# Attention with 32 score products per unit instead of 64, and another order of the first rounds and the last one

**Profiler page.** How to read it: one execution, slowest core, us unless ns; L and a number is a source line. 1 busy time by engine, 2 the same in 40 slices (tenths; PEclk the granted TensorE clock), 3 DMA queues, 4 the chain that set the end, 5 groups by cost and what they waited for, 6 DMA issues and landing times.

```text
span 439.0 us, 21815 instructions
## 1 busy us (share of the span) xinstructions
PE 417.4 (95%) x8525; PEld 395.3 (90%) x8525; DVE 378.7 (86%) x1030; ACT 318.2 (72%) x721; POOL 274.9 (63%) x333
## 2 busy tenths in 40 slices
PE   8879989998999999999999999999999999999874
PEld 6679879898999999999999999999999999999763
DVE  4688889886899999999999999999999999999741
ACT  4544687774877777878787777787878777777662
POOL 3144566764567676776666767667676676776741
PEclk9999999996999999999999999999999999999886
DMA  7422221222222223232322222232322221112211
GB/s 226 173 64 64 52 76 53 56 73 73 66 75 69 74 60 97 73 97 73 90 66 63 81 65 73 73 97 73 97 73 60 83 65 51 34 52 53 53 48 48
DMA packets 40189, 32.86 MB, mean 75 GB/s; under 512 B 3471, under 2 KB 37470, under 8 KB 40158
## 3 DMA queue, kind: packets, MB, share of 16 engines
q1 hardware_dynamic: 40150, 32.43, 26.4%
q10 hardware_dynamic: 8, 0.00, 0.0%
HBM read 15.12 MB, written 8.39 MB: 54 GB/s over the span
## 4 chain that ended last, share of the span: by engine, by line
PE 88%; DVE 4%; issue 4%; ACT 2%; POOL 2%; POOLq 0%; ACTq 0%; DVEq 0%
PE proj L962 21%; PE av_ps L1022 14%; PE s_all L1010 12%; PE s_all L1001 11%; PE proj L986 10%; PE proj L1052 10%; PE proj L954 4%; PE proj L1035 3%; PE proj L1059 1%; DVE scores L795 1%; POOL scores L407 1%; PE proj L1111 1%; DVE score_max L805 1%; ACT h_half L557 1%; PE s_all L962 0%
## 5 line engine op out<-in xcount | busy, mean ns | idle before, releaser
L407 POOL TENSOR_TENSOR scores<-scores,score_max 128x512 f32<-128x512 f32 x128 | 133.6, 1044 | 57.0 <-DVE score_max L805 56.8
L795 DVE TENSOR_TENSOR scores<-s_all,mask_bias 128x512 f32<-128x512 f32 x128 | 84.8, 683 | 24.8 <-PE s_all L1001 20.0
L805 DVE TENSOR_REDUCE score_max<-scores 128x8 f32<-128x512 f32 x128 | 87.1, 681 | 2.2
L557 ACT ACTIVATE h_half<-proj,shift,gain 128x64 f32<-128x64 f32 x256 | 79.1, 415 | 4.4 <-PE proj L1035 2.4
L546 ACT ACTIVATE probs_T<-s_all 128x512 f32<-128x512 f32 x128 | 69.7, 599 | 3.8 <-PE s_all L1010 3.4
L1022 PEld LDWEIGHTS av_ps<-v_blocks,probs_T 128*64 128x64 f32 x2048 | 64.3, 140 | 7.4 <-issue 7.3
L1010 PE MATMUL s_all<-ident,scores 128*128 128x128 f32 x512 | 68.0, 276 | 3.0 <-DVE scores L795 2.2
L1022 PE MATMUL av_ps<-v_blocks,probs_T 128*64 128x34 f32 x2048 | 68.4, 227 | 1.5 <-issue 1.4
L1010 PEld LDWEIGHTS s_all<-ident,scores 128*128 128x128 f32 x512 | 57.9, 142 | 4.2 <-POOL scores L407 4.2
L415 POOL TENSOR_TENSOR h_lo<-h_silu,h_hi 128x512 fp32r<-128x512 f32 x32 | 40.8, 1275 | 31.2 <-ACT h_hi L567 31.2
L400 POOL TENSOR_TENSOR ln_rstd<-ln_var,minus_half 128x2 f32<-128x2 f32 x32 | 23.5, 736 | 55.0 <-DVE ln_var L844 55.0
(11 more groups left out here) (101 smaller groups left out, 856.4 us busy)
## 6 DMA issues: line engine op xcount, KB each, us to landing
v_blocks<-v_stage SPq DMA_DIRECT2D x128, 68.0 KB, 2.1
x_all<-in_x SPq DMA_DIRECT2D x32, 256.0 KB, 3.8
out_dram<-x_all SPq DMA_DIRECT2D x32, 256.0 KB, 2.2
mask_bias<-in_mask_BxS_ff SPq DMA_DIRECT2D x16, 256.0 KB, 3.9
w_emb<-in_L_cond_emb_w SPq DMA_DIRECT2D x1, 1024.0 KB, 7.8
probs_T<-in_L_cond_q_w SPq DMA_DIRECT2D x1, 256.0 KB, 2.9
probs_T<-in_L_cond_k_w SPq DMA_DIRECT2D x1, 256.0 KB, 3.7
probs_T<-in_L_cond_v_w SPq DMA_DIRECT2D x1, 256.0 KB, 4.1
```

The costliest lines, as they stand in the source:

```text
L407: pool.tensor_tensor(scores[:, b, :, :], scores[:, b, :, :], score_max[:, b, :].rearrange("p (j o) -> p j o", o=1).broadcast_to((P, J, N)) ...
L557: last = nc.scalar.activation(h_half[:, c, b, :], y_ps[:, c * UT + b * N:c * UT + (b + 1) * N], ACT.Identity, scale=gain[:, c, bass.ds(u * ...
L795: nc.vector.tensor_tensor(scores[:, b, :, :].rearrange("p (x g) m -> p x g m", g=C), s_all[:, :].rearrange("p (x b g m) -> p b x g m", x=H ...
L805: nc.vector.tensor_reduce(score_max[:, b, :], scores[:, b, :, :], AX.X, ALU.max)\
```

**Starting point.**

| what | value |
|---|---|
| time, median of 3 | 438.29 us |
| the profiled execution: its time / its span | 440.77 us / 439.0 us |
| TensorE busy (PE) | 417.4 us, 95% |
| TensorE weight loads (PEld) | 395.3 us, 90% |
| VectorE busy (DVE) | 378.7 us, 86% |
| ScalarE busy (ACT) | 318.2 us, 72% |
| GpSimd busy (POOL) | 274.9 us, 63% |
| mean granted TensorE clock | 0.974 of 2.4 GHz |
| chain that ended last | PE 88%, of it the scores 11% (L1001) |

**Computes.**

```python
xn = layer_norm(x, norm_w, norm_b)
q = (xn @ q_w + q_b).reshape(B, T, H, -1)
k = (xn @ k_w + k_b).reshape(B, T, H, -1)
att = jnp.einsum('bnhl,bmhl->bnmh', q, k) + (1.0 - mask) * -1000000.0
att = jax.nn.softmax(att, axis=2)
v = ((xn @ v_w + v_b) * src_mask[:, :, None]).reshape(B, T, H, -1)
y = jnp.einsum('bnmh,bmhl->bnhl', att, v).reshape(B, T, D)
scale, shift = jnp.split((jax.nn.silu(emb) @ emb_w + emb_b)[:, None, :], 2, axis=2)
h = layer_norm(y, sb_norm_w, sb_norm_b) * (1.0 + scale) + shift
return x + jax.nn.silu(h) @ out_w + out_b
```

**Patch.** The operands of the scores change places: q is dense and loaded (`q_rows`, 64 columns), k lies in blocks and is streamed, both heads at once (`k_blocks`, 128 columns), so one product gives two heads of one sequence and a unit has 32. The columns of the q and k weights, the layout of the scores in PSUM, the mask and the probabilities follow. k takes q's place in the order and in the banks (VectorE now forms blocks of k, ScalarE copies q). Around it the order of the weight preparation and of the first rounds changes, `w_out` moves to another buffer, TensorE's loop begins at round 3 and takes all rounds up to 30, and the last round is written out anew, with the last unit in two halves of 128 tokens, buffers of its own, and the modulation of the last two units on VectorE.

```diff
-                for b in range(UB):
+                for t in range(NT):
                     for g in range(C):
                         for x in range(HG):
                             rows = slice(32 * x, 32 * x + 32)
-                            at = (b * C + g) * N
-                            for h2 in range(2):
+                            at = (t * C + g) * P
+                            for b2 in range(2):
+                                b = 2 * t + b2
                                 last = nc.tensor.matmul(
-                                    s_bank[x][64 * h2:64 * h2 + 64, at:at + N], q_blocks[rows, g * UB + b, h2, :],
-                                    k_rows[rows, g, b * N:(b + 1) * N], start=True, stop=True)
+                                    s_bank[x][64 * b2:64 * b2 + 64, at:at + P], q_rows[rows, g, b * N:(b + 1) * N],
+                                    k_blocks[rows, g * UB + b, :, :], start=True, stop=True)
...
@@ vector: scores out of PSUM
-                    scores[:, b, :, :].rearrange("p (x g) m -> p x g m", g=C),
-                    s_all[:, :].rearrange("p (x b g m) -> p b x g m", x=HG, b=UB, g=C)[:, b, :, :, :],
+                    scores[:, b, :, :].rearrange("p (x r) m -> p x r m", x=2),
+                    s_all[:, :].rearrange("p (x t r m) -> p t x r m", x=HG, t=NT, m=N)[:, b // 2, 2 * (b % 2):2 * (b % 2) + 2],
...
@@ scalar
-                    probs_T[:, b // 2, :, (b % 2) * N:(b % 2 + 1) * N],
-                    s_bank[b].rearrange("p (j n) -> p j n", j=J), ACT.Exp).then_inc(exp_done, 1)
+                    probs_T[:, b // 2, (b % 2) * 4:(b % 2 + 1) * 4, :],
+                    s_bank[b].rearrange("p (j n) -> p j n", j=4), ACT.Exp).then_inc(exp_done, 1)
...
+            scale_weights(K, 0)
+            scale_weights(K, 1)
             scale_weights(Q, 0)
+            norm_x(0)
+            round_weights(K)
             scale_weights(Q, 1)
-            scale_weights(K, 0)
-            norm_x(0)
-            scale_weights(K, 1)
             evacuate_zT(0)
             round_weights(Q)
-            round_weights(K)
+            scale_weights(V, 0)
+            scale_weights(V, 1)
             norm_x(1)
-            scale_weights(V, 0)
-            evacuate_k(0, first_proj[K])
-            scale_weights(V, 1)
             round_weights(V)
+            evacuate_q(0, first_proj[Q])
...
@@ scalar, the last round; norm_last, tanh_last, round_last take one half (t) of the last unit
+            modulate_h(LAST - 2)
+            tanh_h(LAST - 2)
+            exp_scores(LAST, 0)
...
+            exp_scores(LAST, 3)
+            norm_y(LAST - 1)
+            round_h(LAST - 2)
+            norm_last(0)
+            norm_last(1)
             tanh_h(LAST - 1)
-            norm_y(LAST)
+            tanh_last(0)
             round_h(LAST - 1)
-            modulate_h(LAST, proj[0])
-            tanh_h(LAST)
-            round_h(LAST)
+            tanh_last(1)
+            round_last(0)
+            round_last(1)
...
@@ vector, the last round
+            def modulate_last(t):
+                dve.wait_ge(last_yT_done, t + 1)
+                for c in range(C):
+                    for b2 in range(2):
+                        b = 2 * t + b2
+                        last = nc.vector.tensor_scalar(
+                            last_half[:, c, b * N:(b + 1) * N], last_yT[t][:, c, b2 * N:(b2 + 1) * N],
...
+            invert_sums(LAST - 1, 0)
...
+            norm_y_variance(LAST - 1)
+            silu_h(LAST - 2)
+            form_last_y(0)
+            add_residual(LAST - 3, proj[0])
+            form_last_y(1)
+            modulate_before_last()
+            modulate_last(0)
+            silu_h(LAST - 1)
+            modulate_last(1)
+            silu_last(0)
+            silu_last(1)
+            low_last(0)
+            low_last(1)
             add_residual(LAST - 2, proj[0])
-            silu_h(LAST - 1)
-            add_residual(LAST - 1)
-            silu_h(LAST)
-            add_residual(LAST, proj[0])
+            add_residual(LAST - 1, s_bank[2])
+            add_last_residual(0)
+            add_last_residual(1)
...
@@ tensor, first rounds, loop and last round
             iteration(0, 0)
             iteration(1, 1)
+            iteration(2, 0)
             pe.wait_ge(w_out_lo_ready, 1)
-            for u in range(2, LOOPED):
-                iteration(u, u % 2)
-            loop(pe, iteration)
-            for u in AFTER_LOOP:
-                iteration(u, u % 2)
-            attend(LAST, LAST % 2, 0)
-            attend(LAST, LAST % 2, 1)
+            loop(pe, iteration, PE_TURNS, PE_LOOPED)
...
+            score(LAST)
+            transpose_y(LAST - 2)
+            attend(LAST - 1, 1 - p, 0)
+            attend(LAST - 1, 1 - p, 1)
+            pe.wait_ge(v_staged, NU)
+            project_out(LAST - 3, proj[0])
+            transpose_scores(LAST, 0)
+            transpose_scores(LAST, 1)
+            attend(LAST, p, 0)
+            transpose_scores(LAST, 2)
+            transpose_scores(LAST, 3)
+            attend(LAST, p, 1)
+            pe.wait_ge(h_ready, LAST - 1)
             transpose_y(LAST - 1)
+            transpose_last_y(0)
+            transpose_last_y(1)
+            pe.wait_ge(result_ready, LAST - 1)
             project_out(LAST - 2, proj[0])
-            transpose_y(LAST, proj[0])
-            project_out(LAST - 1)
-            project_out(LAST, proj[0])
+            project_out(LAST - 1, s_bank[2])
+            project_last_out(0)
+            pe.wait_ge(y_done, NU * NT)
+            project_last_out(1)
```

More of the change, by code:

```diff
@@ L165, in cond_self_attention_kernel @@
         cond_T = x_all[:, (NU - 1) * NT:NU * NT, :].rearrange("p t d -> p (t d)").rearrange("p (c b) -> p c b", c=EC)
-        w_out = probs_T[:, :, :, :].rearrange("p t j n -> p (t j n)")[:, 3 * C * D:4 * C * D].rearrange(
-            "p (c d) -> p c d", c=C)
+        w_out = x_all[:, (NU - 2) * NT:(NU - 1) * NT, :]
         emb_sb = cond_sb.rearrange("p (c b) -> p c b", c=2 * C)
+        last_y = z
+        last_yn = q_rows[:, :, :]
+        last_half, last_tanh = (
+            k_blocks[:, :, :, :].rearrange("p x h n -> p (x h n)")[:, i * C * UT:(i + 1) * C * UT].rearrange(
+                "p (c n) -> p c n", c=C) for i in range(2))
+        last_silu = scores[:, :, :, :].rearrange("p b j m -> p (b j m)")[:, 0:C * UT].rearrange("p (c n) -> p c n", c=C)
+        last_hi, last_lo = zT_hi, zT_lo
         proj = [ps(f"proj{i}", [P, 512]) for i in range(2)]
@@ L177, in cond_self_attention_kernel @@
         row_ps = [s_bank[0][:, 0:D], s_bank[1][:, 0:D], av_ps[1][:, 0:D]]
+        last_yT = [s_bank[t][:, 0:C * P].rearrange("p (c n) -> p c n", c=C) for t in range(NT)]
+        last_out = [s_bank[3][:, 0:D], av_ps[0][:, 0:D]]
         first_proj = [proj[1], s_bank[2], proj[1]]
@@ L184, in cond_self_attention_kernel @@
         mod_loaded = sem("mod_loaded")
-        w_loaded = [sem(f"{n}_w_loaded") for n in "qkv"]
+        w_loaded = [sem(f"{n}_w_loaded") for n in "kqv"]
         qkv_b_loaded = sem("qkv_b_loaded")
@@ L259, in cond_self_attention_kernel @@
         result_ready = sem("result_ready")
+        last_stats_done = sem("last_stats_done")
+        last_mv_done = sem("last_mv_done")
+        last_var_done = sem("last_var_done")
+        last_rstd_done = sem("last_rstd_done")
+        last_offset_done = sem("last_offset_done")
+        last_yn_ready = sem("last_yn_ready")
+        last_yT_done = sem("last_yT_done")
+        last_half_ready = sem("last_half_ready")
+        last_tanh_done = sem("last_tanh_done")
+        last_silu_ready = sem("last_silu_ready")
+        last_hi_ready = sem("last_hi_ready")
+        last_lo_ready = sem("last_lo_ready")
+        last_out_done = sem("last_out_done")
+        last_result_ready = sem("last_result_ready")
         ln1_rstd_done = sem("ln1_rstd_done")
@@ L280, in cond_self_attention_kernel, with loop @@
         TURNS = (NU - 2 - LOOPED) // 2
-        AFTER_LOOP = range(LOOPED + 2 * TURNS, NU)
         LAST = NU - 1
-        def loop(eng, iteration):
-            with eng.Fori(0, TURNS) as turn:
+        AFTER_LOOP = range(LOOPED + 2 * TURNS, LAST)
+        PE_LOOPED = 3
+        PE_TURNS = (LAST - PE_LOOPED) // 2
+        def loop(eng, iteration, turns=TURNS, first=LOOPED):
+            with eng.Fori(0, turns) as turn:
                 for k in range(2):
-                    iteration(turn * 2 + (LOOPED + k), (LOOPED + k) % 2)
+                    iteration(turn * 2 + (first + k), (first + k) % 2)
         def is_unit(u):
@@ L316, in load_mask_bias @@
                 if part > 0:
-                    sp.wait_ge(mask_bias_loaded, part * 16)
-                sp.dma_start(mask_bias[:, first * UB:end * UB, :].rearrange("p b n -> p (b n)"),
-                             mask_flat[first * UT:end * UT].partition_broadcast(P)).then_inc(mask_bias_loaded, 16)
+                    sp.wait_ge(mask_bias_loaded, part * 32)
+                for b2 in range(2):
```

(124 more changed lines are left out.)

190 lines of the change are left out of this document (119 added, 71 removed).

**Outcome.** Faster: a run takes 4.5% less time than it did.

The changed kernel took 418.06 us (median of 4 runs, 416.46 to 421.18), the kernel before 438.5 us beside it (median of 4 runs): a ratio of 0.9549, 95% interval 0.9481 to 0.9617. The profiled execution is the longest of the four, 421.18 us with a span of 419.4 us.

What follows compares the result with a forecast made beforehand. The prediction took TensorE to bound the steady rounds, with VectorE next. From 438.3 us it took 13 for the rounds, 5 for the tail and 1 for the head, giving 419 us, between 411 and 432.

Steps and rivals of the forecast that it cites:

- The term for the rounds, 13 us: Steady rounds: a net saving of 0.45 to 0.5 us a round, for 28 rounds 13 us.
- TensorE sets the pace of the steady rounds: Steady rounds: TensorE is busy all the time over 248 us, VectorE 233.52 us of it, 94%.
- Streaming is not what the 1.53 us are made of: Scores on TensorE: a record comes every 12 ns, below 14.5 ns for four streams at once; issue or weight loads are the limit.
- The scores save 0.6 us a round: Scores on TensorE: 64 records of 128 columns, eight at once, take about 0.95 us instead of 1.53.
- VectorE stands next: Steady rounds: VectorE needs 11.47 us of 12.18, so of the 0.6 us saved only 0.45 to 0.5 count.
- Every one of 28 rounds is an average round: Rounds: the saving of 0.45 to 0.5 us was counted alike for 28 rounds, 13 us.
- The tail is worth 5 us: Last attention product to last addition, 17.4 us: halves and the modulation on VectorE save 5 us.
- The head is worth 1 us: Start of the kernel: its new order was counted as saving 1 us.
- The way to the other side: Scores: column halves share one path, 1.86 us, 0.33 more in 31 rounds; kernel at 444 us; chance of slower 0.04.

**Why the time was forecast right, and its largest term wrong.**

The 20 us come from three changes of like size. The scores on TensorE take 1.14 us a round instead of 1.53, since they are 64 records and not 128; the round is 0.27 us shorter for it, 6.6 us in the 24 steady rounds. TensorE's loop takes in rounds 3 and 4, and with that a stop of 2.0 us and the half clock behind it are gone; that alone, put into the kernel before, gave 433.0 us (ratio 0.9869) and 5.7 us in rounds 3 to 6. The new last round is worth 3.4 us by the traces and 5.9 by the times: with the old one the changed kernel took 423.5 us.

The forecast of 419 us was met in part by luck. The term for the rounds, 13 us, was too large for what it was meant to hold, 7.6 us, and a gain of about 5.7 us that was in no term filled the gap.

- **TensorE sets the pace of the steady rounds.** Right. With the scores cut into 64 products again they took 1.92 us instead of 1.14, and the round grew by 0.74 us with them.
- **Streaming is not what the 1.53 us are made of, so fewer records with twice the columns are faster.** Right in its direction. In the new arrangement 128 records of 64 columns take 1.85 or 1.92 us by their order, and 64 of 128 columns take 1.14. First start to last start, a record of 64 columns costs 13.5 ns, (1.93 - 0.217) / 127, and one of 128 columns 15.0 ns, (1.21 - 0.267) / 63. The Trainium skill says in TensorEngine Tiling (Array Packing), Instruction Overhead, that each matmul has about 60 cycles of overhead on this chip and that one should not take a tiling factor from a dimension that is already small; the trace agrees with the direction, 64 columns being hardly cheaper than 128. Whether the 15.0 ns are still issue and loads, or the streams of eight records at once (forecast at 14.5 ns), no run separates.
- **The scores save 0.6 us a round, by falling to about 0.95 us.** This is the term that was mis-sized: they fall to 1.14 and save 0.38. The pace of the records was met, 15.0 ns for a forecast of 14.5. But 0.95 us is the pace times the count, and the 1.53 us that it was taken from hold more than that: 127 steps of 10.8 ns are 1.37 us, and 0.15 us follow from the last start to the transposes. After the change the steps are 0.94 us and that end 0.20. It grew since the last record of 128 columns takes 0.267 us and not 0.217, and the first load of the transposes waits 0.17 us behind the last load of the scores, where it followed after 0.07. With the 32 products in another order it was still 1.14 us. The Trainium skill's TensorEngine Tiling (Array Packing), Key Properties, says that a change of the tiling mode drains the engine; the gap stands just where the scores' tiles of 32 rows give way to full transposes, and in both kernels, but no run shows that the drain makes it.
- **VectorE stands next and takes 0.1 to 0.15 us of the saving a round.** Near in size, 0.11 us, and only half of it hangs on VectorE. The round gained 0.27 us where 0.45 to 0.5 were forecast, 6.6 us in 24 rounds and, at that rate, 7.6 in 28. Some 0.06 us of the 0.11 are lost at the transposes of z and y: those of y now start 0.06 us after ScalarE has their rows ready, in every second round, and ScalarE has them by way of GpSimd from VectorE. With the scores cut in two again, and the rows ready 0.8 us ahead, these stages took the time of the kernel before. The projections take 0.08 us more, with the scores cut in two again as well, so they do not hang on VectorE's pace; the first transposes of the scores give 0.04 back. Why the projections got longer no run singled out.
- **Every one of 28 rounds is an average round.** This is what the sum left out. Rounds 3 to 30 gained 13.6 us after all, since rounds 3 to 6 gained 7.0. The profile of before showed the 2.0 us wait for "issue" in a round of 17.43 us and a granted clock of 0.69 behind it, and I took an average round instead of looking at that one. That the loop's start is the cause is shown by the run with it alone; that code had to be fetched there is only argued.
- **The tail is worth 5 us.** About right: 5.4 us in the traces, and 3.4 to 5.9 of it by the run with the old last round.
- **The head is worth 1 us.** The term had no working, and its size was met by chance: 0.6 us by the start of round 3 in the profiled run, but 3.1 us in the run with the old last round, whose first rounds are the same. In the profiled run the first scores start 3.3 us later, since the products of the weight rows run at half the pace until 16 us. With products on zeros put back behind the first transpose they ran at full pace (four records in 1.12 us instead of 2.04), but the kernel took 419.3 us, no gain. Rounds 0 to 2 give 3.9 us back, although a new wait of 2.5 us for the low part of the output weights stands before the scores of unit 3.
- **The way to the other side, at 444 us: the two column halves of a row group share one path, and a record of 128 columns needs 29 ns.** It did not come; a record took 15.0 ns. Its sum was also off: 438.3 and 31 rounds of 0.33 us are 448.5 us with the tail's gain eaten up, and 444 only with the tail's gain kept.

**What to carry to other kernels.**

Before a saving per round is multiplied by the number of rounds, list the start of every round: a single long one with a stop for "issue" and a low clock behind it was worth nearly as much here as 0.27 us in each of 24. When a new time of a stage is worked out from a pace, take the old one from the pace too, and count the end of the stage in both. Fewer products with more streamed columns were faster here on the same number of columns, but the price of a product must be measured in the arrangement that will run: the same count in another one cost 1.85 us instead of 1.52. Where an engine stops for "issue" near a loop's start, try the loop with more rounds taken in; here that gave 1.3%.

**What the runs showed of the hardware that was not expected.**

- The pace of the score records depends on which operand is streamed: 128 records of 32 rows and 64 columns start 10.8 ns apart, (1.59 - 0.217) / 127, with the streamed operand shared by two neighbours, and 13.5 to 14.0 ns with each streaming its own block. Why is open.
- The Trainium skill gives in TensorE: Matmul & The Clock Gate, Back-to-back issue gap, about 25 ns as the isolated gap of a matmul with up to 64 columns. Spread over eight tiles the records here start 10.8 ns apart, so the isolated gap is not the pace across tiles.
- A stop of 2.0 us cost 5.1 us: 3.1 of them are the half clock behind it, where the attention product took 3.12 us instead of 1.99 and the projections of q and k 4.85 instead of 2.93.
- What follows a stop of like length varies. Behind a wait of 2.5 to 2.6 us in the first rounds the round took 11.81 us in one kernel with 32 products and 13.34 in another, and 16.84 in one with 64 products, at a granted clock of 0.70, where its steady rounds took 12.58.
- The granted clock of the windows in the first 17 us reads 1.00 in the changed kernel, while its products run at half the pace of the same ones in the run with zeros; I take the durations there and not the recorded value. And the same head started its first score at 19.40 us in one run and at 16.90 us in another.
